# Self-attention: turned blocks kept in four and three PSUM banks in place of two, and the last batch's router rows turned behind the values' product

### Which function is being tuned?

```python
def _L1_attn_ref(x, wq, wk, wv, wo):          # 16 heads of 64, T = 128
    q = jnp.einsum('btd,od->bto', x, wq)
    k = jnp.einsum('btd,od->bto', x, wk)
    v = jnp.einsum('btd,od->bto', x, wv)
    ...
    q = apply_rotary_emb(q, cos, sin)
    k = apply_rotary_emb(k, cos, sin)
    ...
    scores = jnp.einsum('bhid,bhjd->bhij', q, k) * scale
    scores = jnp.where(causal, scores, -jnp.inf)
    probs = jax.nn.softmax(scores, axis=-1)
    out = jnp.einsum('bhij,bhjd->bhid', probs, v)
    ...
    return jnp.einsum('btd,od->bto', out, wo)
...
scores = jax.nn.softmax(x2d @ gate_w.T, axis=1)
top_scores, sel = jax.lax.top_k(scores, 2)
...
x = x + _L0_xattn_ref(_layernorm(x), ctx_1024, ctx_1024, ...)
x = x + _L0_attn_ref(_layernorm(x), ...)
x = x + _L0_ffn_ref(_layernorm(x), ...)
x = x + _L1_xattn_ref(_layernorm(x), ctx_1024, ctx_1024, mask, ...)
x = x + _L1_attn_ref(_layernorm(x), ...)
x = x + _L1_ffn_ref(_layernorm(x), ...)
```

### What was edited?

A table `turn_banks` gives every group a bank: queries 2 and 3; keys 6 and 2 (batch 0: 4 and 5); weights 2, 3, 5 and 7; output 3 and 2. A group waits only for the copy of the last group that was turned in its own bank. The gate product in bank 7 waits for the copy of the fourth weights group in place of the mask. In batch 3 the values' product comes ahead of turning batch 2's router rows, and the gate product comes between turning the output and the output product, in place of ahead of both.

```diff
--- before.py
+++ after.py
@@ -1684,6 +1684,13 @@
 
             return tr_dve[on_dve.index(t)] if t in on_dve else tr_act[on_act.index(t)]
 
+        turn_banks = {}
+        for b in range(4):
+            turn_banks.update({query_group(b, i): 2 + i for i in range(2)})
+            turn_banks.update({key_group(b, i): ((6, 2) if b else (4, 5))[i] for i in range(2)})
+            turn_banks.update({weight_group(b, i): (2, 3, 5, 7)[i] for i in range(4)})
+            turn_banks.update({output_group(b, i): 3 - i for i in range(2)})
+
         def place(h):
 
             return 8 * (h // 8) + 4 * (h % 2) + h % 8 // 2
@@ -1714,13 +1721,17 @@
                     emptied[bk] = p_out[u]
                     yield
 
+            held = {}
+
             def turn(t, src, blocks):
                 for j0 in range(0, blocks, 4):
-                    if t >= 2:
-                        pe.wait_ge(*turned(t - 2))
+                    bk = turn_banks[t]
+                    if bk in held:
+                        pe.wait_ge(*turned(held[bk]))
                     for j in range(4):
-                        m = pe.transpose(bank[2 + t % 2][:, 128 * j:128 * j + 128], src(j0 + j), IDN[:])
+                        m = pe.transpose(bank[bk][:, 128 * j:128 * j + 128], src(j0 + j), IDN[:])
                     m.then_inc(*tr_mm.up)
+                    held[bk] = t
                     t += 1
 
             fill = Steps(*(project(*bw) for bw in proj))
@@ -1735,7 +1746,7 @@
                 if b == 0:
                     pe.wait_ge(*ld_ec[4])
                 pe.wait_ge(*r_kept[b])
-                pe.wait_ge(*sc_masked[4 * min(b + 1, 3) + 3])
+                pe.wait_ge(*turned(weight_group(min(b + 1, 3), 3)))
                 for k in range(4):
                     m = pe.matmul(bank[7][:, 0:8], YT[:, k, 128 * b:128 * b + 128], GAT[:, k, :],
                                   start=(k == 0), stop=(k == 3))
@@ -1846,11 +1857,11 @@
             route_step = Steps(route(2))
             fill()
             weights_turned(3)
-            route_step()
             values(3)
             route_step()
             keep_busy(5, 1)
             output_turned(3)
+            route_step()
             output_product(3)
             route_step()
             Steps(route(3)).rest()
@@ -1868,7 +1879,7 @@
 
             def turn(t, dst, j0):
                 act.wait_ge(*tr_mm[t])
-                act.copy(dst[:, j0:j0 + 4, :], bank[2 + t % 2][:].rearrange("p (a b) -> p a b", a=4)).then_inc(*tr_act.up)
+                act.copy(dst[:, j0:j0 + 4, :], bank[turn_banks[t]][:].rearrange("p (a b) -> p a b", a=4)).then_inc(*tr_act.up)
 
             def queries_keys(b):
                 turn(query_group(b, 0), QT2, 0)
@@ -1951,7 +1962,7 @@
             def turn(t, dst, j0):
                 dve.wait_ge(*tr_mm[t])
                 dve.tensor_copy(dst[:, j0:j0 + 4, :],
-                                bank[2 + t % 2][:].rearrange("p (a b) -> p a b", a=4)).then_inc(*tr_dve.up)
+                                bank[turn_banks[t]][:].rearrange("p (a b) -> p a b", a=4)).then_inc(*tr_dve.up)
 
             fill = Steps(*(project(*bw) for bw in proj))
```

### Where does the old version spend its time?

How to read it: one execution, slowest core, us unless ns; L and a number is a source line. 1 busy time by engine, 2 the same in 40 slices (tenths; PEclk the granted TensorE clock), 3 DMA queues, 4 the chain that set the end, 5 groups by cost and what they waited for, 6 DMA issues and landing times.

```text
span 1670.4 us, 29573 instructions
## 1 busy us (share of the span) xinstructions
PE 1617.3 (97%) x11374; PEld 1300.9 (78%) x11374; DVE 1014.1 (61%) x2198; ACT 902.8 (54%) x1718; POOL 147.5 (9%) x107
## 2 busy tenths in 40 slices
PE   7999999999999998999999999999999998999998
PEld 5778888887778877898989988878655567777776
DVE  5777777686553433555555554578544447697765
ACT  6666766663243322545555554578533346676763
POOL 0000000000000002000100010000021103232223
PEclk9999999999999999999999999999999999999999
DMA  6332322222850159987978896889940055788842
GB/s 238 120 109 79 101 88 90 88 76 71 315 175 1 38 172 298 324 261 237 267 219 256 248 266 207 256 227 239 339 188 7 7 195 180 263 312 292 294 164 78
DMA packets 147258, 308.54 MB, mean 185 GB/s; under 512 B 11452, under 2 KB 101564, under 8 KB 135548
## 3 DMA queue, kind: packets, MB, share of 16 engines
q1 hardware_dynamic: 145564, 301.65, 55.9%
q0 software_dynamic: 1536, 4.76, 1.0%
HBM read 225.16 MB, written 81.22 MB: 183 GB/s over the span
## 4 chain that ended last, share of the span: by engine, by line
PE 86%; DVE 5%; ACT 2%; issue 2%; DMA 2%; DVEq 1%; SPq 0%; POOL 0%; ACTq 0%; POOLq 0%
PE bank L128 15%; PE bank L130 15%; PE bank L129 15%; PE bank L1307 6%; PE bank L1711 5%; PE bank L1329 3%; PE bank L1297 3%; PE bank L2296 3%; PE bank L2300 2%; PE bank L2297 2%; PE bank L2331 2%; PE bank L1803 2%; PE bank L1340 2%; DVE WS L2613 1%; PE bank L135 1%
## 5 line engine op out<-in xcount | busy, mean ns | idle before, releaser
L1430 DVE CUSTOM_DVE_ANT_0 TT<-bank,MASK 128x512 f32<-128x512 f32 x256 | 172.9, 685 | 63.7 <-PE bank L1297 63.4
L2613 DVE TENSOR_TENSOR WS<-EW,WS 128x1024 fp32r<-128x1024 f32 (+1 forms) x120 | 146.8, 1233 | 58.0 <-ACT WS L2444 57.0
L1384 ACT COPY PT<-bank 128x512 f32<-128x512 f32 x192 | 111.4, 587 | 106.2 <-PE bank L1307 106.1
L2444 ACT CAST WS<-EW 128x1024 fp32r<-128x1024 f32 (+1 forms) x144 | 139.1, 977 | 50.0 <-PE bank L2300 48.6
L1307 PE MATMUL bank<-IDN,TT 128*128 128x128 f32 x1024 | 153.2, 273 | 0.6 <-ACT PT L1384 0.5
L128 PE MATMUL bank<-BCH,WKT 128*128 128x256 f32 x512 | 149.6, 292 | 3.9 <-DVE BCL L360 3.9
L1376 ACT ACTIVATE TT<-TT,MX 128x1024 f32<-128x1024 f32 x128 | 148.3, 1159 | 3.0 <-DVE MX L1436 3.0
L130 PE MATMUL bank<-BCH,WKT 128*128 128x256 f32 x512 | 145.4, 284 | 0.0
L129 PE MATMUL bank<-BCL,WKT 128*128 128x256 f32 x512 | 145.4, 284 | 0.0
L1307 PEld LDWEIGHTS bank<-IDN,TT 128*128 128x128 f32 x1024 | 122.9, 140 | 25.7 <-issue 8.0
L335 ACT CAST EKH<-bank 128x512 fp32r<-128x512 f32 x64 | 37.4, 585 | 165.9 <-PE bank L130 156.3
(11 more groups left out here) (335 smaller groups left out, 3749.7 us busy)
## 6 DMA issues: line engine op xcount, KB each, us to landing
EW<-in_ewg SPq DMA_DIRECT2D x48, 1024.0 KB, 6.3
KST<-tmp_k SPq DMA_DIRECT2D x43, 768.0 KB, 6.7
tmp_k<-EKH SPq DMA_DIRECT2D x128, 256.0 KB, 3.2
EW<-in_ewg SPq DMA_DIRECT2D x24, 768.0 KB, 5.3
CT<-in_ctxT SPq DMA_DIRECT2D x32, 512.0 KB, 3.4
CN<-in_ctxN SPq DMA_DIRECT2D x32, 512.0 KB, 3.4
BCT<-in_ctxT SPq DMA_DIRECT2D x32, 512.0 KB, 4.4
tmp_k<-EKL SPq DMA_DIRECT2D x64, 256.0 KB, 3.2
```

Of the source, the lines that this page charges most:

```text
L1384: act.copy(PT[:, g % NP], bank[turn_bank[g]][:]).then_inc(*p_act.up)
L1430: dve.tensor_tensor_reduce(TT[:, sl, 512 * kc:512 * kc + 512], bank[(0, 1, 4)[g % 3]][:], MASK[:, b % 2, 512 * kc:512 * kc + 512], 1.0, NE ...
L2444: act.copy(WS[:, i % NR, 0, 0:n * w], EW[q % NE][:, at:at + n * w]).then_inc(*w_high.up)
L2613: dve.tensor_tensor(WS[:, i % NR, 1, 0:n * w], EW[q % NE][:, at:at + n * w], f(WS[:, i % NR, 0, 0:n * w]), ALU.subtract).then_inc(*w_low.up)
```

### How fast was the old version?

| what | us |
|---|---|
| median of the runs | 1673.03 |
| the profiled execution, its own time | 1671.85 |
| its span | 1670.4 |
| TensorE busy, whole span | 1617.3 |
| window 1222 to 1370 (four batches of self-attention) | 148.00 |
| there: PE busy / DVE busy / ACT busy | 142.19 / 67.61 / 53.92 |
| granted TensorE clock, 1222 to 1370 / 1370 to 1390 / 1390 to 1670 | 1.00 / 0.91 / 1.00 |
| one copy of a turned group: ScalarE L1871 / VectorE L1953 | 0.585 / 0.690 |
| one turned block on TensorE (L1722), mean of one | 0.276 (overlapping) |

### What was predicted before the run?

The prediction took TensorE to bound the stage, busy 142.19 of 148 us. Savings of 4.2 us over seven sets and 2.45 in batch 3 sum to 6.7, giving 1673.03 - 6.7 = 1666.3 us, range 1663.6 to 1669.6.

### Did it help?

New time over old: 0.9951, so close to no change.

The kernel after took 1665.29 us (median of five runs, 1663.97 to 1668.07), the kernel before 1673.03 us (five runs, 1670.70 to 1678.64). The ratio is 0.9951, 95% interval 0.9928 to 0.9974: faster, by 4 to 12 us. The kernel after was timed twice more beside new runs of the kernel before, with ratios 0.9941 (0.9919 to 0.9963) and 0.9940 (0.9920 to 0.9959). The first comparison puts the gain at 8 us and the two later ones at 10 us, each within the others' intervals.

A forecast was written before the change was run, and what follows sets the result against it.

The forecast's parts named there:

- The experts behind start as much earlier: After the changed stage: whatever TensorE stops waiting for shortens the stage, and the experts start earlier by the same amount.
- 4.2 us over the first seven sets: Sets before batch 3: two later weights sets save about 0.6 us each, four queries and keys sets 0.5, first weights 0.95.
- the cost of a restart: Turned groups: each short wait also costs a restart; a set of four took 2.38 us where four at 0.45 need 1.80.
- the list of nine: Turned groups: nine short TensorE waits for a bank, 0.3 us each, which the change removes.
- Projections follow each, so no copy comes late: After each of the first seven sets: projections hide the copies, so the 4.2 us saving stands.
- Batch 3: 2.2 us to the start of the values' product, 2.45 in all: Batch 3: values' product starts near 1353.2, not 1355.47; output product near 1360.2 instead of 1362.65.
- Nothing is given back: End of batch 3: positions of batch 2's router are ready before the output product ends, so the 2.45 us saving stays.
- VectorE turns up as the new wait: Strongest way to miss: VectorE's rope and copies become the new wait; with a lower clock in the tail, about 1675 us.
- Sum: 4.2 + 2.45 = 6.7 us: Whole kernel: first seven sets plus batch 3 save 6.7 us, or 0.4%, taking 1673.03 to 1666.3 us.
- a risk on the slow side: Tail: a lower granted clock, already 0.91 from 1370 to 1390, spreads; with VectorE as new wait, about 1675 us.
- Within 0.5%: Whole kernel: time within 0.5% of before, chance 0.79; faster by over 0.5% (below 1664.7) 0.17, slower 0.04.

### Why was the prediction right in time and short of one term?

The main cause of the measured gain is that TensorE no longer waits for copies between turned groups, nor for the normed rows ahead of batch 3's values' product. From the first turned group to batch 3's output product ("the stage") it took 140.24 us before and 133.65 us after, 6.59 us less, at the full clock in both. The second cause is the granted clock: the kernel in which TensorE stops less often was granted the full clock for more of the run, which is worth about 4 us. With idle matmuls put into the old waits, and this stretch still 140.20 us long, the kernel before ran at a ratio of 0.9975 (0.9961 to 0.9989), and its mean clock was 0.9955 where the kernel before has 0.9930 (0.9929 on the same chip).

Point by point:

- "The experts behind start as much earlier": held. The part behind batch 3's output product took 305.98, 306.37 and 306.83 us in three profiles of after, 307.75 and 306.33 in two of before.
- "4.2 us over the first seven sets": measured 4.30 (128.30 against 124.00 us up to batch 3's weights). A set of four groups fell from 2.38 or 2.3 us to 1.75 to 1.82, and the first weights set from 2.75 to 1.75. The sum is right, but not all that the prediction called the cost of a restart is one. Before, eight turned blocks behind a wait took 1.06 us in a queries and keys set, 0.18 more than the 0.88 of an unbroken run: that is the restart. In a later weights set they took 1.17, because the fourth group waits too: VectorE's copy of the second group ended at 1271.20 (1270.51 + 0.69), and TensorE began to load the fourth group only at 1271.31, 0.12 us after the third group's last load. This wait is missing from the list of nine, which counts only the times when no matmul was under way.
- "Projections follow each, so no copy comes late": held; no wait on PE is left there.
- "Batch 3: 2.2 us to the start of the values' product, 2.45 in all": measured 2.14 and 2.29. The values' product itself took 3.76 us behind its wait in place of 3.52. The order alone, with two banks kept, shortened the stage by 1.67 us; the banks alone by 4.92 us, 0.63 of it in batch 3.
- "Nothing is given back" by the positions of batch 2's router: held. The output product runs straight into the positions' matmuls at 1367.88.
- "VectorE turns up as the new wait": it does, once, for 0.9 us, in batch 3, and that was inside the estimate.
- "Sum: 4.2 + 2.45 = 6.7 us": 6.59 in the stage, but some 10 us in the time. The step that failed is leaving the granted clock out of the sum. I named the clock only as a risk on the slow side. It was a cost of the old waits (filling them raised the mean clock), and the change took about 4 us of it away.
- The forecast 1666.3 us met the measured 1665.29 closely partly by luck of the start: the 1673.03 us that it was taken from lies under the 1675.7 us that 45 runs of the kernel before average. The missing clock term and the low start cancel in part. "Within 0.5%" held by a hair in the first comparison (0.9951); the two later ones say 0.9941 and 0.9940, on the other side of that bound.

The Trainium skill, page "TensorE: Matmul & The Clock Gate", section "Part 1: The HAM clock gate", describes a clock that is passed at half or full rate by how busy TensorE has been of late. The trace agrees in one execution of the kernel before: TensorE was busy 2.94 of 5 us around the wait for the normed rows, and the next two stretches of 5 us were granted 0.59 and 0.50. In another execution the same stretch was as thin (2.95 of 5 us) and the clock stayed full. The same page of the Trainium skill, section "A second HAM failure mode: psum-queue depth-cycling", tells of a kernel whose short idle times between groups, on its way round the PSUM banks, make that clock swing. That fits the kernel before with idle matmuls in its waits (ratio 0.9975, mean clock 0.9955 against 0.9930).

What stays open: where in the executions that left no profile the low clock fell, since only two profiles of the kernel before exist and one of them shows it in batch 3; and which of the old waits matter for it. The banks alone, which keep the 1.7 us wait for the normed rows, ran at a mean clock of 0.9964 over five runs, so that wait alone is hardly it; the order alone, which keeps the 0.3 us waits, ran at 0.9951 over ten. So either part by itself gave back about as much clock as both together, and why is not shown. That also bears on why the banks alone were timed as low as the whole change (1665.22 us), with a stage 1.67 us longer: the 0.9964 of their five executions is a higher mean clock than the 0.9954 of the kernel after. Among executions at 0.996 the banks alone averaged 1665.38 us (three) and the kernel after 1664.37 (seven), in the order that the stage gives. These are few runs, and the difference lies within the intervals (0.2% each way).

### What carries over to other kernels?

Where TensorE fills a bank in 0.45 us and its copy with the hand-over takes 0.75 us, two banks are not enough and a third or fourth, idle at that moment, pays; find idle ones by going through who reads which bank when, and place independent TensorE work in the longest of the waits that remain. Price a short wait of TensorE at more than its length: here 6.6 us of waits and restarts stood in the trace, and about 4 us more came from the clock. When a set of groups takes longer than its listed waits say, look at the starts of the weight loads: a wait that is over before the last matmul has drained shows only there. When runs of one kernel spread by several us, compare stretches of the trace and each run's granted clock, not two spans.

### What did the runs show of the hardware?

- Waits of 1.7 us and less, taken together, lowered the granted clock here: the kernel with nine waits of 0.3 us, one of 1.7 and one of 0.7 averaged 0.9930, with the same waits filled by unused matmuls 0.9955, though no useful work moved (stage 140.24 and 140.20 us).
- A release of TensorE by another engine's copy cost time beyond the copy: the chain has 0.14 us between the end of a ScalarE copy and TensorE's next matmul, and the eight matmuls after it took 1.06 us where they take 0.88 when nothing stops them. The 1.17 us of the weights sets hold a second, unlisted wait of about 0.1 us.
- In batch 3 the fall to half clock comes in some executions of either kernel and not in others: the stage took 140.24 and 145.03 us in two executions of the kernel before, and 133.65, 136.89 and 133.65 us in three of the kernel after.
- The blocks of keys loaded in cross-attention come late in some executions of either kernel: 4.4 us of waits in one of two profiles of before, 3.3 us in two of three of after.
